# Maxima products on two halves of the array, by pairs of heads

## What was changed

The 96 stacked rows become two blocks: heads 0 and 1 of a group in rows 0 to 47, heads 2 and 3 in rows 64 to 111, each block followed by its two mask rows (48, 49 and 112, 113). A maxima product contracts only the 48 rows of its two heads; score products still contract all 128 rows. Stacking the queries and storing the mask rows take two transfers where they took one. All of `asked` is set to zero at the start by VectorE; before, only rows from 96 on were, in part there and in part later by GpSimd.

```diff
+HR = len(QPART) * HD0
+PAIR = 2 * HR
+PM = PAIR + 2
+def pair_rows(pair, rows):
+    return slice(P // 2 * pair, P // 2 * pair + rows)
+def mask_rows(pair):
+    return slice(P // 2 * pair + PAIR, P // 2 * pair + PM)
+SCORE_ROWS = [slice(0, P)] * CH
...
             def stack_queries(b):
                 sp.wait_ge(s["q_wr"], 16 * len(QPART) * (b + 1))
+                if b == 0:
+                    sp.wait_ge(s["qst_zero"], 1)
                 for h in range(2):
                     g = slice(2 * h, 2 * h + 2)
-                    sp.dma_start(qst[0:KR, b, g, :], qd[b, g].rearrange("g a t d n -> (a t d) g n"))\
-                        .then_inc(s[f"q_st{2 * b + h}"], 16)
+                    for pair in range(2):
+                        sp.dma_start(qst[pair_rows(pair, PAIR), b, g, :],
+                                     qd[b, g, 2 * pair:2 * pair + 2].rearrange("g a t d n -> (a t d) g n"))\
+                            .then_inc(s[f"q_st{2 * b + h}"], 16)
...
             def stack_keys(a):
-                sp.dma_start(kst[HR * a:HR * a + HR, :, a * NK:(a + 1) * NK],
+                first = P // 2 * (a // 2) + HR * (a % 2)
+                sp.dma_start(kst[first:first + HR, :, a * NK:(a + 1) * NK],
...
-                sp.dma_start(qst[KR:KM, b, 2 * h:2 * h + 2, :].rearrange("a g (t n) -> a (g t) n", t=QT), negm[:, k % 2, :])\
-                    .then_inc(s["a_ng_st"], 16)
+                for pair in range(2):
+                    half = slice(2 * GH * pair * QT // 2, 2 * GH * (pair + 1) * QT // 2)
+                    sp.dma_start(qst[mask_rows(pair), b, 2 * h:2 * h + 2, :].rearrange("a g (t n) -> a (g t) n", t=QT),
+                                 negm[half, k % 2, :]).then_inc(s["a_ng_st"], 16)
...
-            g.memset(asked[KR:, NG0 * NQ // 2:].bitcast(U32), 0).then_inc(s["qst_zero_late"], 1)
...
                 for r in range(2):
-                    last = mm(ps[MAXIMA[t % 2] + r][:, 0:2 * NK], qst[:, b, g, i * P:(i + 1) * P],
-                              kst[:, B * g + b, r * 2 * NK:(r + 1) * 2 * NK], start=True, stop=True)
+                    rows = pair_rows(r, PAIR)
+                    last = mm(ps[MAXIMA[t % 2] + r][:, 0:2 * NK], qst[rows, b, g, i * P:(i + 1) * P],
+                              kst[rows, B * g + b, r * 2 * NK:(r + 1) * 2 * NK], start=True, stop=True)
...
-                mm(ps[SCORES[t % 2]], kst[:, B * g + b, j * P:(j + 1) * P], qst[:, b, g, :],
+                rows = SCORE_ROWS[j]
+                mm(ps[SCORES[t % 2]], kst[rows, B * g + b, j * P:(j + 1) * P], qst[rows, b, g, :],
...
-            v.memset(asked[KR:, 0:NG0 * NQ // 2].bitcast(U32), 0).then_inc(s["qst_zero"], 1)
+            v.memset(asked[:].bitcast(U32), 0).then_inc(s["qst_zero"], 1)
```

More of the change, by code:

```diff
@@ L41 @@
 QPART, KPART = (0, 0, 1), (0, 1, 0)
-KR = len(QPART) * GD
-KM = KR + GH
 HR = len(QPART) * HD0
+PAIR = 2 * HR
[5 more added lines that the diff above has]
+SCORE_ROWS = [slice(0, P)] * CH
 ENT = [(0, 0), (1, 0), (2, 0), (2, 1), (3, 1), (4, 1)]
@@ L252, in build @@
             "ld_ctx ld_x0 ld_x ld_xr ld_wkv ld_wf ld_wl ld_wkv1 ld_cf ld_cb ld_be "
-            "zeros kst_zero qst_zero qst_zero_late v0_zero k1_zero ctx_pad pads ln_xnp "
+            "zeros kst_zero qst_zero v0_zero k1_zero ctx_pad pads ln_xnp "
             "k0_ps k0_hi k0_lo k_wr k_st kones_st q0_ps q0_hi q0_lo q_wr "
@@ L305, in _ @@
             sp.wait_ge(s["k_wr"], 16 * len(KPART))
-            sp.dma_start(kst[KR:KM], kones.bitcast(F16).unsqueeze(1).broadcast_to([GH, B * NG0, CW]))\
-                .then_inc(s["kones_st"], 16)
+            for pair in range(2):
+                ones = kones[2 * pair:2 * pair + 2].bitcast(F16)
+                sp.dma_start(kst[mask_rows(pair)], ones.unsqueeze(1).broadcast_to([2, B * NG0, CW]))\
+                    .then_inc(s["kones_st"], 16)
             stack_keys(0)
@@ L366, in _ @@
             pool.wait_ge(s["ln_xnp"], QT)
-            g.memset(asked[KR:, NG0 * NQ // 2:].bitcast(U32), 0).then_inc(s["qst_zero_late"], 1)
-            pool.wait_ge(s["qst_zero_late"], 1)
             g.memset(wgc[:], 0.0)
@@ L472, in _ @@
                     if k >= 2:
-                        act.wait_ge(s["a_ng_st"], 16 * (k - 1))
+                        act.wait_ge(s["a_ng_st"], 32 * (k - 1))
                     a.activation(negm[:, k % 2, :], ps[MISC][0:QT * 2 * GH, 0:P], ACT.Copy, scale=-1.0)\
@@ L671, in score @@
                 if n == 0:
-                    pe.wait_ge(s["a_ng_st"], 16 * (k + 1))
+                    pe.wait_ge(s["a_ng_st"], 32 * (k + 1))
                 if t >= 2:
@@ L765, in _ @@
             pe.wait_ge(s["k_st"], 16 * GH)
-            pe.wait_ge(s["kones_st"], 16)
+            pe.wait_ge(s["kones_st"], 32)
             pe.wait_ge(s["qst_zero"], 1)
@@ L775, in _ @@
                         if m == 0:
-                            pe.wait_ge(s[f"q_st{k}"], 16)
-                            if k == 2:
-                                pe.wait_ge(s["qst_zero_late"], 1)
+                            pe.wait_ge(s[f"q_st{k}"], 32)
                         maximum(k, m)
```

## The computation

```python
q = (query @ Wq + bq).reshape(B, Nq, 16, 8).transpose(0, 2, 1, 3)
k = (key @ Wk + bk).reshape(B, Nk, 16, 8).transpose(0, 2, 1, 3)
v = (value @ Wv + bv).reshape(B, Nk, 16, 8).transpose(0, 2, 1, 3)
attn = softmax(einsum('bhqd,bhkd->bhqk', q, k) * SCALE, axis=-1)
out = einsum('bhqk,bhkd->bhqd', attn, v)     # then reshape, @ Wo + bo
```

## Baseline

| | |
|---|---|
| median time | 171.09 us |
| the profiled execution: its own time | 171.49 us |
| its span, slowest core (of 165.1 to 169.6 us) | 169.6 us |
| TensorE busy | 148.2 us (87%) |
| VectorE busy | 104.3 us (61%) |
| ScalarE busy | 78.5 us (46%) |
| chain of waits: TensorE / VectorE / DMA | 66% / 18% / 5% |
| value, score, maxima products on the chain | 13%, 10%, 8% |

### Its profile

The page is one execution under the profiler, slowest core; times in us unless marked ns, Lnnn a source line. Parts: engine busy times, 40 slices in busy tenths (PEclk is TensorE's granted clock), DMA queues, the critical chain, the costliest instruction groups (busy, mean ns, idle before and its releaser), DMA issues.

```text
span 169.6 us, 2713 instructions; the slowest of 8 cores (165.1 to 169.6 us)
## 1 busy us (share of the span) xinstructions
PE 148.2 (87%) x956; PEld 82.8 (49%) x956; DVE 104.3 (61%) x296; ACT 78.5 (46%) x174; POOL 30.6 (18%) x35
## 2 busy tenths in 40 slices
PE   6374998796999998999979999899999969999883
PEld 1223575355533434343244463422477749967673
DVE  2059671596596868588785963264436867355860
ACT  3020023230286766666665747778312548315800
POOL 8326429800000075000100000000000300010500
PEclk9999999997599999999999999999999999999999
DMA  5872278403203950403113061000000000000001
GB/s 128 87 231 85 42 145 205 129 1 97 94 0 95 326 165 0 146 0 86 64 27 123 0 188 71 6 4 0 0 0 4 0 0 0 4 0 0 2 4 31
DMA packets 8189, 10.98 MB, mean 65 GB/s; under 512 B 2440, under 2 KB 6912, under 8 KB 8048
## 3 DMA queue, kind: packets, MB, share of 16 engines
q1 hardware_dynamic: 7904, 10.42, 22.5%
q10 hardware_dynamic: 272, 0.39, 0.8%
HBM read 8.56 MB, written 2.18 MB: 63 GB/s over the span
## 4 chain that ended last, share of the span: by engine, by line
PE 66%; DVE 18%; DMA 5%; ACT 4%; issue 3%; POOL 1%; SPq 0%; DVEq 0%; ACTq 0%; POOLq 0%
PE banks L692 13%; PE banks L679 10%; PE banks L663 8%; DVE mx L1077 6%; DMA xs<-x 5%; PE banks L603 5%; PE banks L568 4%; PE banks L613 3%; PE banks L910 3%; PE banks L977 2%; DVE xn L1043 2%; PE banks L848 2%; ACT pt L451 2%; PE banks L888 2%; PE banks L728 1%
## 5 line engine op out<-in xcount | busy, mean ns | idle before, releaser
L1077 DVE TENSOR_REDUCE mx<-banks 128x4 f32<-128x616 f32 x64 | 48.5, 795 | 19.0 <-PE banks L663 18.8
L451 ACT ACTIVATE pt<-banks 128x512 f32<-128x512 f32 x80 | 45.0, 593 | 20.0 <-PE banks L679 19.6
L679 PE MATMUL banks<-asked,keys 128*128 128x512 f16 x80 | 30.6, 390 | 0.8 <-ACT pt L451 0.6
L663 PE MATMUL banks<-keys,asked 128*128 128x308 f16 x128 | 28.3, 306 | 3.1 <-DVE mx L1077 3.1
L692 PE MATMUL banks<-pt,v 128*32 128x512 f32 x192 | 25.6, 605 | 0.0
L663 PEld LDWEIGHTS banks<-keys,asked 128*128 128x128 f16 x128 | 12.0, 104 | 14.5 <-DVE mx L1077 6.7
L568 PE MATMUL banks<-zeros 128*128 128x512 bf16 x44 | 17.1, 509 | 2.1 <-DVE zeros L1051 1.2
L679 PEld LDWEIGHTS banks<-asked,keys 128*128 128x128 f16 x80 | 8.1, 104 | 21.2 <-ACT pt L451 15.6
L385 POOL TENSOR_TENSOR rstd<-ve,consts_f 128x2 f32<-128x2 f32 x3 | 2.1, 709 | 82.9 <-DVE ve L1036 82.9
L603 PEld LDWEIGHTS banks<-wkv,ctx_wide 112*128 112x128 f32 x64 | 10.3, 240 | 1.6 <-issue 1.5
L603 PE MATMUL banks<-wkv,ctx_wide 112*128 112x36 f32 x64 | 10.1, 312 | 0.8 <-ACT v L423 0.8
(11 more groups left out here) (176 smaller groups left out, 206.8 us busy)
## 6 DMA issues: line engine op xcount, KB each, us to landing
w_late_s<-w_late SPq DMA_DIRECT2D x4, 596.0 KB, 4.2
q_parts<-qp SPq DMA_DIRECT2D x12, 128.0 KB, 2.4
asked<-q_parts SPq DMA_DIRECT2D x8, 192.0 KB, 3.4
xr<-xT SPq DMA_DIRECT2D x1, 1024.0 KB, 5.5
xs<-x SPq DMA_DIRECT2D x1, 768.0 KB, 9.6
consts_b<-const_b SPq DMA_DIRECT2D x1, 608.0 KB, 5.1
k_parts<-kp SPq DMA_DIRECT2D x3, 154.0 KB
keys<-k_parts SPq DMA_DIRECT2D x4, 115.5 KB
```

What stands on the lines that cost most here:

```text
L451: a.activation(pt0[:, t % PT, :], ps[SCORES[t % 2]], ACT.Exp, scale=SCALE0).then_inc(s["a_exp"], 1)
L663: last = mm(ps[MAXIMA[t % 2] + r][:, 0:2 * NK], qst[:, b, g, i * P:(i + 1) * P], kst[:, B * g + b, r * 2 * NK:(r + 1) * 2 * NK], start=Tru ...
L679: mm(ps[SCORES[t % 2]], kst[:, B * g + b, j * P:(j + 1) * P], qst[:, b, g, :], start=True, stop=True).then_inc(s["a_s"], 1)
L1077: v.reduce_max(mx[:, k % 2, :, m % 2, m // 2].rearrange("p (r a) -> p r a", r=2), banks[:, at:at + 2, 0:2 * NK].rearrange("p r (a k) -> p ...
```

## Measured

The kernel now needs 3.7% more time.

The changed kernel takes 178.41 us (median, 177.45 to 179.11) where the one before takes 171.22 us. The ratio of undisturbed executions is 1.0368, with a 95% interval of 1.0227 to 1.0509: slower by 3.7%, about 6.3 us.

The account below looks back on a forecast made before the run. TensorE was taken to set the pace of the first attention from about 45 to 110 us. 171.1 - 6.5 (pairs side by side) + 8.8 (tiling changes) = 173.4 us, range 164.5 to 181.5.

Parts of the forecast that it names:

- the steady stretch: First attention, about 45 to 110 us, where TensorE sets the pace: about 50 of 64 pairs gain 6.5 us and cost 8.8 us.
- Two products of a pair stream side by side: Maxima products on two separate halves of 64 rows run together: 0.13 us less per pair, 6.5 us over 50 pairs.
- A change of tiling costs about 0.10 us, to row tiles as to column tiles: Between scores and pairs on TensorE: 1.75 new changes per pair at 0.10 us, 8.8 us more over 50 pairs.
- The first pairs cost nothing, as VectorE's maxima set their pace: Pairs outside the about 50 where TensorE sets the pace wait for VectorE's maxima; the sum gave them no gain or cost.
- Memset and transfers are hidden: Before the first statistics: memset grows to about 3.6 us within 7.73 us of VectorE idle; more transfers cost only queue time.
- The strongest way to slower: After each tiling change weights can't be loaded ahead: another 0.1 us at every new change, 182 us; slower overall had 0.37.

## Afterwards

### Why the prediction's range held and its cause did not

The forecast was 173.4 us, hardly slower, by a loss in the steady stretch; 164.5 to 181.5 us was the range. The kernel took 178.41 us, 3.7% slower. That this lies in the range is luck: the loss that the sum forecast came to about 1 us, not clear of the noise, and most of the rest comes from something that the sum had no term for. The main cause is TensorE's granted clock at the start of the attention: with halves in the maxima products of the first two jobs it stays at its half level until 45 to 56 us, where with all 128 rows it is back by about 36 us on most cores. With the new stacking and halves in those two jobs alone the kernel was 3.0% slower than before (175.49 us); with 128 rows put back in those two and halves in the other six, 1.2% (173.03 us); with 128 rows in all eight, 0.6% (172.85 us).

- **Two products of a pair stream side by side: right.** At the full clock a pair's records span 0.30 us, not 0.43, no longer than the record of one of its two products (0.302 in the middle of 128). The Trainium skill, "TensorE: Matmul & The Clock Gate", Part 3 (packing small matmuls), says that several matmuls on tiles of the array run concurrently; the trace agrees, with these numbers.
- **A change of tiling costs about 0.10 us, to row tiles as to column tiles: right.** A pair starts 0.32 us after a score, not 0.21. The Trainium skill, "TensorEngine Tiling (Array Packing)", Key Properties, says that changing the tiling mode drains the engine; the trace agrees in that every change shows a delay of 0.10 to 0.11 us, but it does not show what fills the delay. The return to a score shows 0.24 us after the pair, where 0.13 of streaming and 0.10 of change were reckoned.
- **The steady stretch (60 to 100 us here, where TensorE sets the pace) loses a little: not refuted, but the size was too big.** Gain and cost were reckoned at 6.5 and 8.8 us, 2.3 us more over 50 pairs. By the ratios, halves in the six later jobs (48 pairs) added 0.0117 - 0.0061 = 0.56%, about 1.0 us, but the two intervals overlap (1.0011 to 1.0223 and 0.9997 to 1.0125). By the traces, the stretch from first to last score is 75.0 us with them and 74.4 without, in the middle over the cores at the full clock. TensorE's busy time in 40 us rose from 37.82 to 38.41 us, so part of the added time probably fell into its idle time.
- **The first pairs cost nothing, as VectorE's maxima set their pace: wrong.** This is the step that failed: the sum put the pairs outside the steady stretch at nothing and had no term for the granted clock. At first the pace held, with pairs about 0.7 us apart in both kernels, but the clock did not come back. Between 35 and 55 us it stood at 0.50 on the changed kernel's core 0, so everything else there ran at half rate too: the queries' products, the value projections, the first scores (0.63 us in the records instead of 0.39). From first pair to first score it was 16.3 us instead of 13.2, and the scores took 78.5 us instead of 73.8. That the clock does this, and not the halves by themselves, is shown by cores of one kernel: with 128 rows in those jobs the start took 13.2 us on a core with the clock back at 35 us and 16.6 us on one where it fell again; with halves and an added product of zeros ahead of each of the first 15 pairs it took 14.0 us on the core that kept the full clock and 20.5 us on one that did not.
- **Memset and transfers are hidden: not refuted.** With the new stacking and 128 rows everywhere the kernel took 172.85 us, 0.6% more, with an interval that reaches 1, and its first pairs began no later (26.7 to 30.0 us over its cores, 28.3 to 30.9 before). The memset was 3.47 us (3.6 reckoned) and ended with 4.31 us of VectorE's idle time left.
- **The strongest way to slower, weights that can't be loaded ahead after a change (182 us): its condition came true, its price did not.** The weights of a pair after a score are now loaded only when the pair starts, where they were loaded 0.21 us ahead, but no second 0.1 us shows: the whole delay is 0.11 us.

The parts add up, from ratios: 0.6% stacking, 0.6% halves in six jobs, 2.4% halves in two jobs (3.01 - 0.61), together 3.6% of the 3.7%. Only the 2.4% is clear of the noise.

What stays open: which property of the halves holds the clock down (two products at once, fewer rows in use, or a shorter pair that leaves TensorE idle longer between waits for VectorE) was not tried. Nor was a change that raises the clock on every core with the halves kept: the added products of zeros did so on some cores only, and the time stayed at 177.97 us. Some cores also lose the clock for a few us near the end (0.86 and 0.78 after 165 us on the changed kernel's slowest core), in kernels with 128 rows too; on core 0 the time from the last value product to the end was 47.5 us instead of 45.8. From the last score to the end it is 51.4 or 51.5 us on four of the changed kernel's eight cores, on four with 128 rows in all jobs, on four with halves in the first two alone, on seven with 128 rows in the first two and on one with the added products, against 49.8 or 49.9 on all eight of the kernel before, in one profiled execution each. So it is hardly part of the 2.4%; it may be part of the 0.6%, but what brings it was not tried. On the slowest cores of the two profiled executions (169.6 and 175.8 us) it is 1.6 of the 6.2 us.

### What to carry to other kernels

A saving on TensorE in a stage where another engine sets the pace is not free of consequences: read the granted clock of that stage before and after, since every product behind it pays for a lower one. Split an experiment by where in time an edit acts, and not only by what it does: the same one-line change was worth 0.1 to 0.2 us a job late, not clear of the noise, and 2 us a job early. And tile where neighbours share the tiling: with scores on the full array on both sides, each pair pays two changes that take back more than running side by side gives (0.08 us a pair).

### What the runs showed of the hardware that was not expected

TensorE's records can show an engine that is busy throughout and still held at the half clock: 4.78 to 5.00 us of each 5 us between 35 and 55 us, at 0.50. In the kernel before, the records of 35 to 40 us show it busy for 3.54 us of 5, at 1.00, and no stretch at the half level around there lasted longer than 7 us on any core. And adding products to raise the clock (15 of 128x512) raised it on average and gave no time back, 177.97 us: on the cores that still lost the clock, the added products ran at half rate as well (0.61 us each in the records instead of 0.39).
